# A tile-by-tile first stage, interleaved transposes and an earlier finish in a fused attention and FFN kernel

**Profile.** One profiled execution on the slowest core, in us unless ns is written; L12 is line 12 of the kernel. 1 busy time (PEld: TensorE's weight loads), 2 busy tenths in 40 slices (PEclk: granted clock), 3 DMA queues, 4 the chain that ended last, 5 costly groups with the idle time before them and its releaser, 6 DMA issues.

```text
span 3410.2 us, 55774 instructions; the slowest of 8 cores (3400.6 to 3410.2 us)
## 1 busy us (share of the span) xinstructions
PE 3242.9 (95%) x19504; PEld 1682.8 (49%) x19504; DVE 1550.1 (45%) x4306; ACT 955.1 (28%) x1738; POOL 79.3 (2%) x156
## 2 busy tenths in 40 slices
PE   2899999999999999999999999999999998999992
PEld 2655555555555555544444444446444446444441
DVE  5845666666666666620101153212346123132337
ACT  2535656566666666520101101012000002000000
POOL 1000000000000000000000000000000000000000
PEclk9999999999999999999999999999999999999996
DMA  9918768667667776783323767532576332445459
GB/s 164 149 20 108 100 96 107 95 92 101 91 98 100 104 99 92 163 225 116 101 87 105 188 173 189 151 99 63 181 178 160 113 102 70 127 127 173 127 168 300
DMA packets 125550, 434.96 MB, mean 128 GB/s; under 512 B 14432, under 2 KB 57440, under 8 KB 106848
## 3 DMA queue, kind: packets, MB, share of 16 engines
q0 software_dynamic: 15744, 144.79, 31.8%
q1 hardware_dynamic: 109536, 286.62, 27.3%
HBM read 483.85 MB, written 159.38 MB: 189 GB/s over the span
## 4 chain that ended last, share of the span: by engine, by line
PE 90%; DMA 4%; DVE 4%; DVEq 1%; issue 1%; SPq 0%; ACT 0%; ACTq 0%; POOLq 0%
PE pb L493 26%; PE pb L545 26%; PE pb L681 24%; PE pb L596 5%; PE pb L580 3%; DVE stx L862 2%; DMA y<-XREG 2%; DMA XREG<-ss_in 1%; PE pb L662 1%; PE pb L649 1%; PE pb L606 1%; PE pb L574 1%; PE pb L576 1%; PE pb L690 1%; DMA XREG<-s_y 1%
## 5 line engine op out<-in xcount | busy, mean ns | idle before, releaser
L493 PE MATMUL pb<-BIG,WREG 128*128 128x512 bf16 x4256 | 1084.1, 379 | 4.6 <-DMA WREG<-wq 4.6
L681 PE MATMUL pb<-WREG,BIG 128*128 128x512 bf16 x4096 | 905.3, 379 | 1.2 <-ACT XREG L825 1.2
L545 PE MATMUL pb<-WREG,BIG 128*128 128x512 bf16 x4096 | 884.7, 379 | 0.0
L681 PEld LDWEIGHTS pb<-WREG,BIG 128*128 128x128 bf16 x4096 | 400.6, 98 | 483.9 <-issue 1.5
L545 PEld LDWEIGHTS pb<-WREG,BIG 128*128 128x128 bf16 x4096 | 400.6, 98 | 482.4
L493 PEld LDWEIGHTS pb<-BIG,WREG 128*128 128x128 bf16 x4256 | 395.7, 97 | 340.3 <-issue 7.7
L781 ACT ACTIVATE WREG<-pb 128x512 bf16<-128x512 f32 x704 | 415.7, 599 | 281.9 <-PE pb L580 229.6
L1012 DVE BATCH_NORM_STATS2 XREG<-XREG 128x6 f32<-128x512 bf16 x128 | 88.3, 693 | 694.1 <-ACT XREG L811 693.8
L791 ACT COPY XREG<-pb 128x387 f32<-128x387 f32 x512 | 246.6, 482 | 141.7 <-PE pb L596 141.0
L811 ACT CAST XREG<-pb 128x512 bf16<-128x512 f32 x128 | 75.0, 586 | 718.9 <-PE pb L545 717.5
L596 PEld LDWEIGHTS pb<-XREG,WREG 128*128 128x128 bf16 x3072 | 219.1, 98 | 113.9 <-issue 4.3
(11 more groups left out here) (101 smaller groups left out, 1884.5 us busy)
## 6 DMA issues: line engine op xcount, KB each, us to landing
WREG<-s_w SPq DMA_DIRECT2D x256, 512.0 KB, 3.9
WREG<-wq POOLq DMA_DIRECT2D x32, 1024.0 KB, 11.2
s_w<-wo POOLq DMA_DIRECT2D x32, 1024.0 KB, 27.7
s_w<-wb POOLq DMA_DIRECT2D x32, 1024.0 KB, 27.5
y<-XREG SPq DMA_DIRECT2D x64, 512.0 KB, 5.7
BIG<-xin POOLq DMA_DIRECT2D x20, 1024.0 KB, 62.9
s_at<-WREG SPq DMA_DIRECT2D x128, 128.0 KB, 10.3
BIG<-s_at SPq DMA_DIRECT2D x16, 1024.0 KB, 17.2
```

Source lines behind the costliest of these rows:

```text
L493: mm = pe.matmul(bank[:], lhs[:, kt * 128:kt * 128 + 128], BT[:, x0:x0 + 4, kt * 128:kt * 128 + 128], start=(kt == 0), stop=(kt == KT - 1))
L545: mm = pe.matmul(pb[tt][:], RR[:, g, 4 * pc + k, 128 * tt:128 * tt + 128], WP[pc][:, 512 * k:512 * k + 512], start=(pc == 0 and k == 0), s ...
L681: mm = pe.matmul(pb[tt][:], RR[:, 1, 4 * pc + k, 128 * tt:128 * tt + 128], WP[pc][:, 512 * k:512 * k + 512], start=(pc == 0 and k == 0), s ...
```

**Old kernel.**

- median of 3 runs: 3412.65 us
- the profiled execution: 3411.78 us, span 3410.2 us on core 5
- cores: 3400.6 to 3410.2 us, mean granted clock 0.984 to 0.987
- PE busy: 3242.9 us, 95%
- VectorE busy, ScalarE busy: 1550.1 us (45%), 955.1 us (28%)
- chain that ended last: PE 90%, DMA 4%, DVE 4%
- DMA in 0 to 50, 50 to 100, 100 to 150, 150 to 200 us: share 0.96, 1.02, 1.01, 0.23; 162, 166, 166, 41 GB/s
- DMA in 3350 to 3410 us: share 0.98, 320 GB/s
- VectorE, statistics of the first tiles begin at: 37.82, 43.03, 50.14, 57.30 us
- VectorE, last normalization of the ramp: 205.70 us, for 1.35 us
- four transposes groups (32) of one tile: 3.57 us at the start of a stage, 1.79 us later

**Reference program.**

```python
def layer(x):
    h = ln(x)
    Q, K, V = h @ Wq.T, h @ Wk.T, h @ Wv.T        # 32 heads, one K, one V
    Q, K = rope(Q), rope(K)
    for i in range(0, S, 256):                    # windows of 512
        a = sigmoid(Q[i:i+512] @ K[i:i+512].T * SCALE)
        a = a / a.sum(-1, keepdims=True)
        w = a @ V[i:i+512]                        # blended with the previous window
    x = x + ln(out @ Wo.T)
    h = ln(x)
    base = h @ W_base.T + b_base
    gate = softmax(h @ W_gate.T); thr = sigmoid(h @ W_thr + b_thr) * 0.125
    w = relu(gate - thr); w = w / w.sum(-1)       # 1 where the sum is 0
    moe = einsum(h @ A_w, w, B_w) * 2.0           # 8 adapters of rank 16
    return x + ln(base + moe)
```

**Patch.** There are six parts.

- The six constant loads are split: TensorE waits for the identity alone. The rope tables are loaded after the fifth tile of x, and only the first rope waits for them. K's and V's weights are loaded ahead of the second tile.
- The ramp goes by tiles in place of chunks. Tile r's transposes alternate with its K and V products (128 columns each, in one loop), and queries are spread over the tiles. The chunk with the tiles on either side is the second and no longer the first. Transposes use two PSUM banks in place of four.
- ScalarE takes the root of tile r+1 behind its second copy of tile r, and VectorE runs a rope one tile later than its data are there.
- Transposes of the next half's first tile stand between the last matmuls of the stage before, and ScalarE copies more of them. The half's mean and scale are computed after the gates.
- Finishing of the first half: two tiles in each of the column chunks 1 to 4 of the second half, with four output buffers.
- Tail: ScalarE scales a tile in four parts, and VectorE adds and stores each part.

```diff
 def ramp_stream():
+    for r in range(NX):
+        ch = r // 4
+        for k in range(4):
+            out.append(("t", r, k))
+            if k == 0 and r > 0:
+                out.append(("f", r - 1, 3))
+                if r % 4 == 0:
+                    out.append(("k", ch - 1))
+                    if ch - 1 in QUERY_OF:
+                        todo += [("q", n, QUERY_OF[ch - 1], p) for n in range(RAMPH) for p in range(8)]
+            elif k > 0:
+                out.append(("f", r, k - 1))
+            span = 8 if ch in (1, 2) else 4
+            pos = (r - 4) % 8 if ch in (1, 2) else r % 4
+            if todo:
+                queries(4 * (span - pos) - k)
+    out += [("f", NX - 1, 3), ("k", 4)]
+    return out + [("q", n, 3, p) for n in range(RAMPH) for p in range(8)]
...
+            sp.dma_start(out=ident[:], in_=ident_in.ap()).then_inc(s_id, 16)
+            sp.wait_ge(x_ld[4], 16)
+            sp.dma_start(out=COS, in_=cos_in.ap()).then_inc(s_tab, 16)
+            sp.dma_start(out=SS, in_=ss_in.ap()).then_inc(s_tab, 16)
...
             x_load(0)
-            x_load(1)
             gp.dma_start(out=wk_sb, in_=wk.ap()).then_inc(kv_ld, 16)
             gp.dma_start(out=wv_sb, in_=wv.ap()).then_inc(kv_ld, 16)
-            for r in (2, 3, 4, 5):
+            for r in (1, 2, 3, 4):
...
+                elif ev[0] == "f":
+                    pe.wait_ge(tx_ac, 4 * r + q + 1)
+                    for kt in range(8 * q, 8 * q + 8):
+                        xt = BT[:, sl, kt * 128:kt * 128 + 128]
+                        mk = pe.matmul(kb[:, 128 * j:128 * j + 128], wk_sb[:, kt * 128:kt * 128 + 128], xt,
+                        mv = pe.matmul(vb[:, 128 * j:128 * j + 128], xt, wv_sb[:, kt * 128:kt * 128 + 128],
...
                             if pc == 7:
                                 mm.then_inc(o_pe, 1)
+                                if ci == 15 and 3 <= tt <= 6:
+                                    turn_part(0, 0, tt - 3)
...
                             if pc == 7:
                                 adapted(c, tt)
+                                if g == 0 and c == 7 and 3 <= tt <= 6:
+                                    turn_part(1, 0, tt - 3)
...
+                    if grp == 1 and r + 1 < NX:
+                        x_sqrt(r + 1)
...
+                ac.wait_ge(nm_dv, tt + 1)
+                for q in range(4):
+                    t = BT[:, tt, 1024 * q:1024 * q + 1024]
+                    ac.activation(t, t, AF.Identity, scale=rs8[:, tt:tt + 1],
+                                  bias=nm8[:, tt:tt + 1]).then_inc(fn_ac, 1)
...
-                    if g == 1 and c <= 6:
-                        for k in ((c,) if c < 6 else (6, 7)):
-                            v.wait_ge(fl_ld, 16 * (k + 1))
-                            v.wait_ge(yl_ld[1], 16 * (k + 1))
-                            finish_tile(k, XB[0], XB[1])
+                    if g == 1 and 1 <= c <= 4:
+                        finish_tile(2 * c - 2)
+                        finish_tile(2 * c - 1)
```

More of the change, by code:

```diff
@@ L29, with queries @@
 NU = 128
-CHUNK_TILES = [[16, 17, 18, 19]] + [[4 * i + j for j in range(4)] for i in range(4)]
+CHUNK_TILES = [[0, 1, 2, 3], [16, 17, 18, 19], [4, 5, 6, 7], [8, 9, 10, 11], [12, 13, 14, 15]]
 TILE_ORDER = [t for ch in CHUNK_TILES for t in ch]
+QUERY_OF = {0: 0, 2: 1, 3: 2, 4: 3}
 def slot_of(t):
     return t if t < 16 else t - 4
[L39 to L44, removed]
 def ramp_stream():
     out = []
[L49 to L54, removed]
+    todo = []
+    def queries(left):
+        for _ in range(-(-len(todo) // left)):
+            out.append(todo.pop(0))
+    for r in range(NX):
[16 more added lines that the diff above has]
+    return out + [("q", n, 3, p) for n in range(RAMPH) for p in range(8)]
 PIECES = [(n, i) for n in range(H - 2) for i in range(4)]
@@ L93 @@
 for ev in RAMP + ATT:
-    if ev[0] == "k" and ev[2] == 7:
+    if ev[0] == "k":
         ROPE_IDX["k", ev[1]] = len(ROPE_IDX)
@@ L98, with turn_count @@
 NROPE = len(ROPE_IDX)
+ROPE_BANK = {}
+ROPE_PREV = {}
+for k, ri in ROPE_IDX.items():
+    kind = [m for m in ROPE_IDX if m[0] == k[0]]
+    place = kind.index(k)
+    ROPE_BANK[k] = (0, 1)[place % 2] if k[0] == "q" else (5, 7)[place % 2]
+    if place >= 2:
+        ROPE_PREV[k] = ROPE_IDX[kind[place - 2]]
+TURN_COPY = {}
+for g in range(2):
+    for tt in range(8):
+        for grp in range(4):
+            ours = grp % 2 == 0 or (g == 1 and (tt == 0 or (tt == 1 and grp == 1)))
+            TURN_COPY[g, tt, grp] = "ac" if ours else "dv"
+def turn_count(g, tt, grp, engine):
+    keys = list(TURN_COPY)
+    return sum(TURN_COPY[k] == engine for k in keys[:keys.index((g, tt, grp)) + 1])
 def p_col(r, j):
@@ L172, in build_nc @@
         s_const = sem("s_const")
+        s_tab = sem("s_tab")
+        s_id = sem("s_id")
         s_ones = sem("s_ones")
@@ L272, in sync_program @@
         def sync_program(sp):
-            for dst, src in ((ident, ident_in), (mask_sb, mask_in), (al_sb, al_in), (bthr_sb, bthr)):
+            sp.dma_start(out=ident[:], in_=ident_in.ap()).then_inc(s_id, 16)
+            for dst, src in ((mask_sb, mask_in), (al_sb, al_in), (bthr_sb, bthr)):
                 sp.dma_start(out=dst[:], in_=src.ap()).then_inc(s_const, 16)
-            sp.dma_start(out=COS, in_=cos_in.ap()).then_inc(s_const, 16)
-            sp.dma_start(out=SS, in_=ss_in.ap()).then_inc(s_const, 16)
+            sp.wait_ge(x_ld[4], 16)
+            sp.dma_start(out=COS, in_=cos_in.ap()).then_inc(s_tab, 16)
+            sp.dma_start(out=SS, in_=ss_in.ap()).then_inc(s_tab, 16)
             def w_load(wi):
@@ L366, in sync_program @@
                     ci = 8 * g + c
-                    if g == 1 and c <= 6:
[L368 to L372, removed]
+                    if g == 1 and c == 0:
+                        for b in range(2):
+                            sp.wait_ge(y_st[b], 16 * 8)
+                        sp.wait_ge(yn_dv, 16)
+                        fin_load(sp, 0)
                     for pc in range(8):
@@ L376, in sync_program @@
                             y_store(8 + 2 * c - 1)
+                        if g == 1 and 2 <= c <= 5:
+                            k = 2 * (c - 2)
+                            if pc == 1:
+                                out_stores(sp, k)
+                                fin_load(sp, k + 1)
+                            if pc == 4:
+                                out_stores(sp, k + 1)
+                                if c < 5:
+                                    fin_load(sp, k + 2)
+                                else:
+                                    tail_load(sp, 0)
+                                    tail_load(sp, 1)
                         if 128 + 8 * ci + pc + 8 < 256:
@@ L394, in sync_program @@
             for b in range(4):
[L395 to L401, removed]
+                sp.wait_ge(out_st[b], 16 * 16)
         def fin_load(sp, k):
@@ L417, in out_stores @@
                 sp.wait_ge(out_dv, o + 1)
-                sp.dma_start(out=y2.ap()[k, :, 1024 * q:1024 * q + 1024],
-                             in_=OS[out_slot(o)]).then_inc(out_st[out_slot(o)], 16)
+                sp.dma_start(out=y2.ap()[k, :, 1024 * q:1024 * q + 1024], in_=OS[q]).then_inc(out_st[q], 16)
         def gpsimd_program(gp):
@@ L436, in gpsimd_program @@
             x_load(0)
-            x_load(1)
             gp.dma_start(out=wk_sb, in_=wk.ap()).then_inc(kv_ld, 16)
             gp.dma_start(out=wv_sb, in_=wv.ap()).then_inc(kv_ld, 16)
-            for r in (2, 3, 4, 5):
+            for r in (1, 2, 3, 4):
                 x_load(r)
             wq_load(0)
+            x_load(5)
             x_load(6)
-            x_load(7)
             wq_load(1)
-            for r in range(8, 16):
+            for r in range(7, 16):
                 x_load(r)
-            gp.wait_ge(r_pe, ROPE_IDX["k", 0] + 1)
-            gp.wait_ge(v_pe, 1)
+            gp.wait_ge(r_pe, ROPE_IDX["k", 1] + 1)
+            gp.wait_ge(v_pe, 2)
             for r in range(16, 20):
@@ L485, in tensor_program, with q_part @@
         def tensor_program(pe):
[L486 to L491, removed]
+            pe.wait_ge(s_id, 16)
+            def q_part(key, p, lhs, x0):
+                bank = pb[ROPE_BANK[key]]
+                if p == 0 and key in ROPE_PREV:
+                    pe.wait_ge(r_ac, ROPE_PREV[key] + 1)
                 for kt in range(4 * p, 4 * p + 4):
@@ L517, in tensor_program @@
                                           BT[:, sl, kt * 128:kt * 128 + 128], ident[:])
                     mm.then_inc(tx_pe, 1)
[L519 to L534, removed]
-                                       start=(kt == 0), stop=(kt == KT - 1))
-                    if j == 3 and p == 1:
-                        mm.then_inc(v_pe, 1)
-                else:
+                elif ev[0] == "f":
+                    r, q = ev[1], ev[2]
+                    ch, j = r // 4, r % 4
+                    sl = slot_of(TILE_ORDER[r])
```

(167 more changed lines are left out.)

117 lines of the change are left out of this document (48 added, 69 removed).

**After the run.** Run time went down by 1.7%.

The changed kernel takes 3352.47 us (median of 4 runs, 3351.96 to 3356.01) against 3412.63 us. The ratio is 0.9828, with a 95% interval of 0.9809 to 0.9848: 59 us or 1.7% faster, where 85 us were forecast and the range ended at 3348. The forecast gave "faster by over 2%" a chance of 0.86; the measured gain lies within 2%, to which it gave 0.12. The profiled span falls from 3410.2 to 3351.4 us. Ratios and profiled spans leave disturbed runs out; a median can hold some.

The account below looks back on a forecast made before the run. TensorE was taken as busy for 95% of the span, so only its idle time and the tail could be won: ramp 36, turns 17 and tail 32 sum to 85 us, giving 3328 us, 8 times in 10 between 3312 and 3348.

Parts of the forecast that it names:

- The ramp, forecast 36: Start of the kernel, up to the third head's queries: claimed to end about 36 us earlier.
- VectorE runs steadily only from some 30 us: Ramp: VectorE begins with the first tile, weights delay the second; at 7.2 us a tile, last normalization at 190, before 206.
- the delay of the second tile: Ramp: K's and V's weights, loaded ahead, delay the second tile of x, so VectorE runs steadily from some 30 us.
- the second term: Ramp, behind the last normalization: about 44 us of K, V and two query pieces become little more than two pieces of 6.92.
- The narrow K products: Ramp: K's narrow products cost no more than V's 128 in 7.15 us; TensorE needs 8.9 us a tile with queries.
- The rival of the prediction: TensorE at slow clock all through the ramp, which ends 100 us later; kernel about 3465 us; slower was given 0.02.
- The turns, forecast 17: Turns between stages: waits and slow first transposes go nearly whole, 17 us.
- the waits that were named: Turns: TensorE's waits of 12.3 and 3.3 us, claimed to go nearly whole.
- the slow first transposes: Turns: first transposes taking 3.57 against 1.79 us, a slowness claimed to go nearly whole.
- The tail, forecast 32: End of the kernel: with VectorE free of first-half tiles, the DMA-bound tail moves forward by about 32 us.
- The first stores: Tail: claimed to come at about 3302 us in place of 3335.2; TensorE was done with that tile at about 3296.
- keep its length: Tail: being DMA-bound at about 9.6 us a tile, it was claimed to stay as long and only move forward.

**Why the prediction was right in its direction and wrong in its size.**

**Main cause of the measured outcome.** The profiled span is 58.8 us shorter (3351.4 against 3410.2) from three places: 25.8 us at the tail, 17.0 in the ramp, 15.8 at the two turns between stages. The largest single piece is shown by a run: with nothing changed but the first half's tiles, and their loads and stores, moved from behind column chunks 1 to 4 to behind 3 to 6, the time from the last matmul to the end grew from 38.3 to 57.8 us. VectorE no longer sits with tiles of the first half when the second half's first tile is ready, so the first stores of the tail, which is bound by DMA, go out 39.2 us ahead of the last matmul in place of 10.9. The gains of the ramp and of the turns are read from the traces of the two kernels; no run puts their parts back one by one. The 26 us that are missing from the forecast are mostly the ramp's, 19 of them.

**The ramp, forecast 36, measured 17.0.** The step that failed is "VectorE runs steadily only from some 30 us", with the last normalization at 190 us. Measured, it is at 205.98 against 205.70 before: no gain at all. VectorE begins 24 us earlier but runs out of tiles again and again until the eighth has landed at 89.2 us. The loads of x, of K's and V's weights, of two heads' query weights and of the rope tables go through DMA engines that are full (share 1.01 and 1.02, 163 and 172 GB/s landed from 20 to 40 and from 40 to 60 us), and the change removes none of these bytes. It even puts one load of 1.05 MB more ahead of the eighth tile, the second head's query weights, so that this tile lands at 89.2 us in place of 81.3; in the kernel before its statistics began at 85.98 us and waited for nothing. The change lets VectorE start early and wait later: 34.8 us of waits for x in place of one wait of 36.5 for the tables. That the landing time is the bound up to the eighth tile was shown by three runs. With the tables loaded first again the second tile's statistics began 3.6 us later, but the eighth's at 88.3 us, and the kernel took 3352.23 us, no more. With the two heads' query weights not loaded the eighth tile's statistics began 10.8 us earlier, the last normalization came at 195.5 and the profiled span was 8.5 us shorter. With the fifth to the eighth tile normalized ahead of the next tile's statistics the fifth was ready 12 us earlier and the last less than 2.

The arrival time could have been worked out before: at 165 GB/s a load of 1.05 MB takes 6.4 us, and eight tiles, four weights and 1.3 MB of tables make 13.9 MB ahead of the eighth tile's end, 84 us. The loads begin at some 3 us, which puts the estimate at 87 against the 89.2 measured. The prediction added the delay of the second tile and left out the loads behind it.

The Trainium skill, page "DMA: Bandwidth & Descriptors", section Specifications, gives about 358 GB/s as the limit that the memory (HBM) sets for one core. The trace agrees as far as it goes: x and the weights are float32 in memory and bfloat16 where they land, so 165 GB/s landed are some 330 GB/s read. No run here separates that limit from others.

**The ramp, what held.** Less work stands behind the last normalization: 32.3 us to the third head's queries in place of 49.5, a gain of 17.2. The terms that the prediction names do not add up to its 36: 16 us up to the last normalization (206 to 190), and behind it 44 us shrinking to little more than two query pieces of 6.92 us, which is up to 30, make 46. Measured were nothing and 17.2. So the second term was too large as well, and that the forecast was no further off is luck: it put in 10 us less than its own terms give. The narrow K products cost what was forecast, with TensorE at 8.8 us a tile with queries (8.9 forecast) and busy throughout from 160 to 200 us. In this part TensorE is as much a bound as VectorE: with ScalarE's roots taken ahead of its copies from the eighth tile on the last normalization came 4.1 us earlier, 1.5 of them from an earlier landing, and the ramp's end only 1.2.

**The slow clock.** The rival of the prediction was that TensorE stays slow through the whole ramp. It came in small. The granted clock was 0.83, 0.84 and 0.67 in the three stretches of 20 us from 20 to 80 us, in which TensorE stood idle for 8.6 us up to 39.6 us and for 11.9 us up to 76.0 us, and 1.00 from 140 us on. TensorE's waits up to the third head fell by about 19.5 us (from 82.0 to 62.5) and the ramp by 17.0; the 2.5 between them are put down to the slower clock, which is argued and not measured by itself.

**The turns, forecast 17, measured 15.8.** The size was right within about 1 us, and the waits that were named went as forecast: 16.6 us of them became 5.3. Of the slow first transposes only the first turn's are gone. In the second turn ScalarE waited 6.3 us for the stores of the first half's results before it went on, and TensorE 3.4 behind it, with a granted clock of 0.76 from 2828 to 2836 us; the 32 transposes behind that wait took 3.57 us in place of 1.79, as in the kernel before. The Trainium skill, page "TensorE: Matmul & The Clock Gate", Part 1, says that an idle array is clocked at 1.2 GHz in place of 2.4 GHz; the trace agrees, with twice the time for the same transposes behind the wait.

**The tail, forecast 32, measured 25.8.** The mechanism was right: VectorE was held by tiles of the first half, as the run with the later finish shows, and the tail is bound by DMA (share 0.99 at 293 GB/s from 3300 to 3320 us). Two sizes were off. The first stores were forecast 6 us behind the first tile's last matmul and came 10.7 behind it (3263.25 to 3273.95), because VectorE first takes the second tile out of PSUM and adds the first tile only then: 4.7 us. And the tail did not keep its length: from first store to end it grew from 75.0 to 77.5 us. Together they are 7.2 us, where the tail fell short by 6.2.

**What to carry to other kernels.**

Where loads fill the DMA queue, an engine that starts earlier can just wait later, as VectorE did here: add up the bytes ahead of each tile and compare its landing with the time at which the engine would want it, for every tile and not the first alone. Look also at which load a change puts ahead of which: one load of weights more ahead of the eighth tile costs that tile some 6.4 us, by the estimate above, of the 7.9 by which it landed later. What shortened this ramp, by the two traces, was to leave less work behind the last tile, which needs no earlier data. Work of an earlier group that is hidden behind a later one should be over well before the last chunk, since the tail begins when the first result of that chunk can be stored.

**What the runs showed that was not expected.**

In the tile-by-tile ramp a missing weight comes back through three engines: moving one weight load behind three tiles of x gave a second wait of TensorE for query weights (9.4 us in two waits against 4.3 in one), and VectorE's waits for roots rose by 10 us, so that the seventh normalization was 4 us early and the last 4 us late. The kernel took 3358.95 us in place of 3352.47.

Normalizing four tiles up to 12 us earlier gave TensorE 7.4 us less waiting for tiles, and the kernel no time (3352.01 us).
